# First layer of a graph-attention kernel: the division by the softmax denominators moved from one VectorE product per row group to eight ScalarE copies

### What does this kernel compute?

```python
def _gat_layer(h, adj_mask, W_l, lw, lb, a):
    Wh = h @ W_l
    u = Wh @ L1 @ a
    v = Wh @ L2 @ a
    e = leaky_relu(u + v.T + c, 0.2)
    scores = where(adj_mask, e, NEG_INF)
    att = softmax(scores, axis=1)
    return elu(att @ Wh)

h = relu(layernorm(x)); h_in = h; outs = [h]
for i in range(2):
    h = 0.2 * h_in + 0.8 * _gat_layer(h, mask, W[i], lin_w[i], lin_b[i], attn[i])
    outs.append(h)
x = x + concatenate(outs) @ mlp_w + mlp_b
h = relu(layernorm(x))
a = (adj == 1)
x = x + concatenate([a @ h / a.sum(1), h]) @ weight + bias
```

### Which lines change?

In the first layer, for the groups E = 0 to 6, VectorE's product `att = av * (1 / denominator)` is taken out. VectorE's reciprocal now releases ScalarE, and ScalarE's `row_exp` begins with eight copies, one for each row tile of 128 rows (64 columns), each scaled by that tile's column of `rd`, then waits for the last of them and goes on with the clip and the exponential as before. The group E = 7 and the second layer keep the product on VectorE. The argument of `denominators` in the second layer becomes the group's full number, since the function now looks at it.

```diff
                 def row_exp(E):
                     act.wait_ge(mn_r, E + 1)
                     if E < NG - 1:
+                        for it in range(IT):
+                            last = nc.scalar.activation(att[:, it, :], av[:, it, 0:C], ACT.Copy, scale=rd[:, it:it + 1])
+                        last.then_inc(at_r, 1)
+                        act.wait_ge(at_r, E + 1)
                         nc.scalar.activation(ee, att[:, :, :], ACT.Relu, scale=-1.0).then_inc(clip, 1)
                         act.wait_ge(clip, E + 1)
                     nc.scalar.activation(ee, ee, ACT.Exp, scale=-1.0 if E < NG - 1 else 1.0).then_inc(ex_r, 1)
...
                 def denominators(E):
                     ec.sync()
-                    ec.mark(nc.vector.reciprocal(rd[:, :], av[:, :, C]))
-
-                def attend(E):
-                    ec.sync()
-                    last = nc.vector.tensor_tensor(att[:, :, :], av[:, :, 0:C], wide(rd[:, :]), ALU.mult)
+                    last = nc.vector.reciprocal(rd[:, :], av[:, :, C])
                     if E < NG - 1:
                         last.then_inc(mn_r, 1)
                     else:
                         ec.mark(last)
+
+                def attend(E):
+                    ec.sync()
+                    ec.mark(nc.vector.tensor_tensor(att[:, :, :], av[:, :, 0:C], wide(rd[:, :]), ALU.mult))
...
                     off_mask(0, n, 2)
                     if g > 0 and r == 1:
                         lonely_add(g - 1)
-                    if g > 0 and r == 2:
-                        attend(g - 1)
                     on_mask(0, n, 3)
```

More of the change, by code:

```diff
@@ L244, in gnn_program @@
         red, ech, mn_r, ex_r = sem("sums_added"), sem("row_chain"), sem("exp_arg"), sem("exp_done")
-        clip = sem("exp_arg_clipped")
+        clip, at_r = sem("exp_arg_clipped"), sem("rows_divided")
         hg_in = [sem(f"h0_loaded{i}") for i in range(2)]
@@ L1269, in _ @@
                         if r == 2:
-                            denominators(g - 1)
+                            denominators(NG + g - 1)
                         if r == 3:
@@ L1366, in _ @@
                 roots(6)
-                denominators(7)
+                denominators(NG + 7)
                 pick_half(4)
```

### What did one profiled run look like?

How to read it: one execution, slowest core, us unless ns; L and a number is a source line. 1 busy time by engine, 2 the same in 40 slices (tenths; PEclk the granted TensorE clock), 3 DMA queues, 4 the chain that set the end, 5 groups by cost and what they waited for, 6 DMA issues and landing times. The chain is left out here.

```text
span 1750.7 us, 50197 instructions
## 1 busy us (share of the span) xinstructions
PE 1534.7 (88%) x21779; PEld 1489.1 (85%) x21779; DVE 1533.0 (88%) x2473; ACT 1274.4 (73%) x1411; POOL 89.7 (5%) x124
## 2 busy tenths in 40 slices
PE   2358888888988888888779999999999999799998
PEld 2257778888878878787779999999999999799998
DVE  7789999999999999999788877879688788986665
ACT  3758798989888888889689999999999994000000
POOL 1300000101000010101010000000000000000000
PEclk9679999999999999999889999999999999999999
DMA  7988999999999999998121211122121111233231
GB/s 275 286 306 322 375 364 396 348 410 372 409 385 392 388 384 403 361 410 303 54 51 44 56 43 56 44 68 62 38 62 48 52 54 27 62 116 86 88 93 42
DMA packets 114876, 356.01 MB, mean 203 GB/s; under 512 B 9184, under 2 KB 17376, under 8 KB 114656
## 3 DMA queue, kind: packets, MB, share of 16 engines
q1 hardware_dynamic: 91040, 304.27, 46.5%
q0 software_dynamic: 9152, 29.43, 6.2%
q10 hardware_dynamic: 14464, 19.11, 3.3%
HBM read 325.45 MB, written 27.33 MB: 202 GB/s over the span
## 5 line engine op out<-in xcount | busy, mean ns | idle before, releaser
L460 ACT ACTIVATE region<-ub,bigv 128x1024 uint8<-128x1024 f32 x1024 | 1096.0, 1151 | 38.9 <-PE bank L1511 11.2
L1505 PE MATMUL bank<-wsplit,region 128*128 128x195 bf16 x8192 | 786.5, 250 | 43.9 <-DVE region L830 35.6
L1505 PEld LDWEIGHTS bank<-wsplit,region 128*128 128x128 fp8e3 x8192 | 693.2, 99 | 56.3 <-DVE region L830 37.2
L1511 PE MATMUL bank<-wsplit,region 128*128 128x130 f16 x8192 | 556.4, 221 | 66.7 <-DVE region L840 65.2
L1511 PEld LDWEIGHTS bank<-wsplit,region 128*128 128x128 fp8e3 x8192 | 499.3, 98 | 93.0 <-DVE region L840 89.1
L840 DVE SCALAR_TENSOR_TENSOR region<-region 128x512 uint32<-128x512 uint32 x512 | 338.7, 681 | 22.7 <-DMA m_d<-region 13.3
L830 DVE SCALAR_TENSOR_TENSOR region<-region 128x512 uint32<-128x512 uint32 x512 | 334.4, 681 | 10.8 <-ACT region L460 10.7
L852 DVE TENSOR_SCALAR region<-region 128x4096 uint8<-128x4096 int32 x128 | 292.1, 2282 | 0.6 <-DMA region<-in_adj 0.6
L1718 PE MATMUL bank<-wsplit,region 128*128 128x129 f16 x4096 | 243.5, 222 | 11.1 <-DVE region L1337 11.1
L1718 PEld LDWEIGHTS bank<-wsplit,region 128*128 128x128 fp8e3 x4096 | 241.4, 99 | 12.4 <-DVE region L1337 12.3
L1337 DVE TENSOR_SCALAR region<-region 128x512 uint32<-128x512 uint32 x256 | 100.2, 423 | 43.0 <-PE bank L1718 37.6
(11 more groups left out here) (193 smaller groups left out, 677.2 us busy)
## 6 DMA issues: line engine op xcount, KB each, us to landing
region<-in_adj SPq DMA_DIRECT2D x128, 2048.0 KB, 10.9
region<-codes_d SPq DMA_DIRECT2D x128, 256.0 KB, 2.7
codes_d<-region ACTq DMA_DIRECT2D x64, 256.0 KB, 6.3
ub<-u_d POOLq DMA_DIRECT2D x16, 512.0 KB, 8.2
hg<-h_d POOLq DMA_DIRECT2D x16, 256.0 KB, 6.3
stg<-m_d POOLq DMA_DIRECT2D x16, 256.0 KB, 5.0
region<-in_x SPq DMA_DIRECT2D x4, 512.0 KB, 6.8
h_d<-wsplit POOLq DMA_DIRECT2D x4, 512.0 KB, 4.2
```

The costliest lines, as they stand in the source:

```text
L460: last = nc.scalar.activation(sv[:, b, :], ub[G % 2][:, :], ACT.Relu, bias=bigv[l][:, t:t + 1], scale=BIG)
L1505: return nc.tensor.matmul(acc_on[it], columns(onb[U % NS], it, b), wsplit[:, c * TC + 2 * q + b, 0:WC], start=(c == 0 and q == 0 and b == ...
L1511: return nc.tensor.matmul(acc_off[it], columns(offb[U % NO], it, b), woff[:, c * TC + 2 * q + b, WO:WO + WF], start=(c == 0 and q == 0 and ...
```

### How fast was the old version?

| | |
|---|---|
| time, median of 3 runs | 1750.88 us (1749.9 to 1751.87) |
| the profiled execution: its own time | 1752.64 us |
| the profiled execution: span of its instructions | 1750.7 us |
| mean granted TensorE clock | 0.971 of full speed |
| busy: PE / DVE / ACT / POOL | 1534.7 / 1533.0 / 1274.4 / 89.7 us |
| idle of DVE ahead of the adjacency conversions (L852), waiting for loads | 0.6 us in all |
| landing of one 2 MB adjacency load, median | 10.9 us |

### What was predicted before the run?

VectorE's queue was taken to bound the first layer; seven products removed at 0.60 us each give 4.2 us, and ScalarE's copies add nothing, so 1750.9 - 4.2 = 1746.7 us, range 1745.0 to 1750.2.

### Did it help?

About level: a run takes 0.24% less time than it did.

| | before | after |
|---|---|---|
| median of 10 runs each | 1750.83 us (1749.77 to 1754.67) | 1747.28 us (1744.04 to 1748.71) |
| ratio, 95% interval | | 0.9976 (0.9968 to 0.9985) |
| span of the profiled execution | 1750.7 us | 1745.5 us |

By the ratio the kernel is 0.24% faster, about 4.2 us, with an interval of 2.6 to 5.6 us; 4.2 us was forecast. The medians of the table differ by 3.55 us.

A forecast was written before the change was run, and what follows sets the result against it.

The forecast's parts named there:

- 7 x 0.60 us of work: First layer, VectorE's queue: one product less in each of seven groups moves the next mask by 0.60 us, 4.2 us in all.
- the price of one copy: ScalarE, first layer: a 64-column copy estimated at 0.18 us, from a line through 512 and 1024 columns; 1.4 us for eight.
- the delay of the ramps: ScalarE, after the division's copies in each changed group: ramps resume about 0.4 us later than before and later ones stay ahead.
- the bound used beside it: ScalarE: even at 0.63 us per copy, clip and exponential end near 241.8, before VectorE asks at about 243.4.
- the loads would take the gain back: First layer: adjacency loads truly limit, so the 4.2 us return as conversion waits, 1750.9 us; within 0.2%, chance 0.31.
- The other rival: First layer: on top, copies delay ScalarE's code eviction and VectorE's masks about 0.3 us per group, near 1753 us; chance 0.05.

### Why was the prediction right, and where two of its steps were off?

The prediction was 1746.7 us, 4.2 us faster, because VectorE's queue sets the first layer and loses 7 x 0.60 us of work, while ScalarE does the division in time that it has. Measured: 1747.28 against 1750.83 us, ratio 0.9976 (0.9968 to 0.9985), which is 2.6 to 5.6 us. The mechanism was right. That the ratio meets the 4.2 us so closely is in part luck: the runs of either kernel scatter by up to 5 us, and the medians differ by 3.55 us.

**Main cause: the product left a queue that has no idle time.** In the first layer VectorE was busy for 599.25 of 600 us between 200 and 800 us before the change and for 598.71 after it. One group of rows took 94.88 us and takes 94.27. With the product put back on VectorE, its result unused and ScalarE's copies kept, the kernel took 1752.31 us where the kernel before took 1752.37 on the same chip, and a group 94.90 us. With the product three times it took 1760.78 us and a group 96.10 us. So each product costs 0.61 us of a group on average, though the profile gives it a duration of 0.68 us: the step from its start to the next operation's start (235.90 to 236.50 in the kernel before, while the product itself ends at 236.58) is the price, since neighbouring operations overlap at their ends. The Trainium skill, "VectorE: DVE Perf Modes", section "The TRN2 errata", gives (N + 151)/0.96 ns for a float32 `tensor_tensor` add, 691 ns at 512 elements; the trace's 680 ns for this product is near it. As a price on the full queue it was the step of 0.60 us that counted.

**ScalarE's added work was free.** Before the change it had 67 us of idle time in those 600 us, and its result is wanted late: after the change its exponential, which follows the copies, ends 3.6 us behind the reciprocal, and VectorE reaches `elu`, which reads it, 8.2 us behind the reciprocal in the first group and about 9.2 us in the others. With the copies done twice the kernel took 0.9981 of the time of before (0.9972 to 0.9989), which can't be told from the changed kernel's 0.9976. With the copies done four times VectorE stood idle ahead of `elu` in every group, 4.6 us in all, and the time rose to 1.0009 of before. So the limit is bracketed: there is room for one set of copies more, and not for three.

**Two steps were mis-sized: the price of one copy, and the delay of the ramps that hangs on it.** The prediction drew a line through a 512-column and a 1024-column operation and took 0.18 us for a copy of 64 columns, 1.44 us for eight; the trace shows 2.02 us for eight. One copy is 0.335 us long, and from copy to copy it is (2.02 - 0.335)/7 = 0.24 us. ScalarE's ramps resume 3.47 us behind the reciprocal (237.32 - 233.85) where they resumed 2.59 us behind it (237.81 - 235.22), so 0.9 us later and not the 0.4 us that the prediction gave. Its own terms make 0.27 us (1.44 us of copies less the 1.17 us by which ScalarE starts sooner, at the reciprocal's end, 235.41, and not at the product's, 236.58); with 2.02 us they make 0.85. The line was drawn through two different forms: the 512-column clip has constants for scale and bias, the 1024-column ramp has a bias per partition, and the copy a scale per partition. A 512-column operation with a scale per partition (and a 16-bit output) took 0.713 us where one with constants took 0.632; a line through 0.713 and the ramp's 1.160 us gives 0.32 us for 64 columns, near the 0.335 measured. The Trainium skill, "ScalarE: Activation LUTs", section "What ACT_TABLE_LOAD costs", prices an operation with constants at 186 ns + 0.833 ns per element, adds some 93 ns for each operand of one value per partition, and lets neighbours overlap by 93 ns: an estimate of 332 ns for this copy, of which 239 ns count in a row of them. The trace agrees: a mean of 335 ns, and 0.24 us from copy to copy. The miss cost nothing, as the bound used beside it (0.63 us each) still ended before VectorE reached `elu`.

**That the loads would take the gain back holds for a small part at most.** The prediction named as a rival that the adjacency loads are the true limit behind VectorE, so that the 4.2 us come back as waits for them. VectorE's waits for adjacency were 0.6 us before and 1.1 us after, 1.6 us with the copies done twice, 0.6 us with the copies done four times, and none is listed with the product back on VectorE beside the copies, once or three times. These are single executions; they fit a loss of half a microsecond of the 4.2, which the measured interval of 2.6 to 5.6 us can neither show nor exclude. Whether the 2 MB loads could feed a VectorE that is faster still was not tried.

**That the copies would delay masks was not seen.** The other rival was that later copies hold up ScalarE's eviction of the transposed codes, or its ramps, and so VectorE's masks. From 100 to 839 us no wait of VectorE for ScalarE is listed before or after the change, or with the copies done twice; with the copies done four times the only ones are the 4.6 us ahead of `elu`. The waits for ramps, 3.6 us before as after, all lie behind 839 us, at the end of the layer's masks.

### What carries over to other kernels?

On an engine that is busy for 99.9% of a stage, an operation moved away was worth its start-to-start step, times its count, as long as nothing close behind (here the loads) becomes the limit. The length of the period, here a group of rows, shows it to a few hundredths of a microsecond in single executions (0.60 to 0.63 us), while the end-to-end times of either kernel scatter by up to 5 us. For the engine that takes the work over, its price matters less than two other numbers: how much idle time it has per period, and when its result is asked for, which has to be read in more than one period, because the first one can have fewer steps in it. Splitting one operation into eight is fine where there is slack, and the small operation is to be priced from rows with the same kinds of operands.

### What was not expected of the hardware?

Eight ScalarE copies of 64 columns took 2.02 us, while one operation on the same 512 columns took 0.63 us. Even if all of the 0.63 us went by columns, 64 of them would be 0.08 us, against 0.24 us from copy to copy: at 64 columns most of the cost was not that of the elements.
